# The second attention and the mixture of experts in one block, with two norms inside the attention's last steps, and another order of the projections' VectorE work

## The diff under test

The attention takes the code of the experts' block in (`behind`), so that each engine runs on into it without the end of a block. Weights are loaded and split while the attention runs. Heads of chunks 0 to 2 are loaded as soon as they are stored; the norm after the attention and the one ahead of the experts run for these three chunks between the attention's last ten quarter steps, with squares and shifts on VectorE; those of chunk 3 run between the first expert steps. In both projections VectorE subtracts the high part first in a step, not last; in the second attention's all values are cleaned before the first maximum. `load_z`, `turn_z`, `up`, `down` and the gate's functions do what they did, with other waits and banks. The core of the diff:

```diff
+
+    def square_on_dve(self, dve, c):
+        dve.wait_ge(self.centred, c + 1)
+        d = self.d[:, self.at[c]]
+        dve.tensor_tensor(self.sq[:, self.at[c]], d, d, ALU.mult).then_inc(self.squared, 1)
+
+    def add_shift_on_dve(self, dve, c):
+        dve.wait_ge(self.scaled, c + 1)
+        dve.tensor_scalar(self.dst[:, self.at[c]], self.d[:, self.at[c]], self.shift(c * CHUNK // SEQ), None, ALU.add)\
+           .then_inc(self.shifted, 1)
...
@@ -603,6 +601,11 @@
 
     def step_on_dve(self, dve, t):
         k, val = self.k, self.val
+        s = self.at(t, 4 if self.rotary else 1)
+        if s is not None:
+            dve.wait_ge(self.hi_done, s + 1)
+            dve.tensor_tensor(val[:, s, :], val[:, s, :], self.of(self.part[0], s), ALU.subtract)\
+               .then_inc(self.rest1, 1)
         s = self.at(t, 0)
         if self.rotary and s is not None:
             dve.wait_ge(self.exped, s + 1)
@@ -622,11 +625,6 @@
             dve.wait_ge(self.cosined, s + 1)
             dve.tensor_tensor(val[:, s, :], self.bank[2], self.sin[:, self.pos(s)], ALU.mult)\
                .then_inc(self.swap_drained, 1)
-        s = self.at(t, 4 if self.rotary else 1)
-        if s is not None:
-            dve.wait_ge(self.hi_done, s + 1)
-            dve.tensor_tensor(val[:, s, :], val[:, s, :], self.of(self.part[0], s), ALU.subtract)\
-               .then_inc(self.rest1, 1)
 
     def clean_values(self, dve, c):
...
@@ -738,6 +731,13 @@
         def at_rows(p, rows):
             return slice(TILE_ROWS * p, TILE_ROWS * p + rows)
 
+        if behind:
+            own = Core()
+            own.exp_done, own.ring_free, own.evacuated, own.stored = exp_done, ring_free, evacuated, operands.stored
+            own.ring_entries, own.halves, own.quarters, own.z_stored = len(order), HALVES, LAST, z_stored
+            early.close()
+            then = behind(ctx, own)
+
         block = ctx.enter_context(nc.Block())
 
...
@@ -780,11 +781,17 @@
                 if it + RING < UNITS:
                     sp.wait_ge(exp_done, GROUP * STEPS * (it + 1))
                     operands.load(sp, it + RING)
+                if behind and it == 0:
+                    then.load_weights(sp)
                 if causal and it:
                     store_z(it - 1)
+                if behind and it in (3, 5, 7):
+                    then.load_z(sp, it // 2 - 1)
             if causal:
                 store_z(UNITS - 1)
-                sp.wait_ge(z_stored, 16 * GROUP * UNITS)
+            if behind:
+                then.load_z(sp, CHUNKS - 1)
+                then.on_sp(sp)
 
         @block.tensor
...
@@ -881,10 +888,12 @@
             proj.norm_on_pe(pe)
             for t in range(2, proj.LAST):
                 proj.step_on_pe(pe, t)
-            for c in range(CHUNKS):
-                proj.turn_values(pe, c)
-                lead(first[2 * c:2 * c + 2])
-            lead(first[2 * CHUNKS:])
+            proj.turn_values(pe, 0)
+            proj.turn_values(pe, 1)
+            lead(first[0:2])
+            proj.turn_values(pe, 2)
+            proj.turn_values(pe, 3)
+            lead(first[2:])
             proj.scores_may_begin(pe)
             pe.wait_ge(operands.ones_set, 16 * 2 * RING)
             for g in range(LAST):
@@ -899,8 +908,14 @@
                 if g:
                     values(g - 1)
                 extras(entries(g))
+                if behind:
+                    then.tail_on_pe(pe, g)
             values(LAST - 1)
+            if behind:
+                then.last_variance(pe)
             turn(UNITS - 1)
+            if behind:
+                then.on_pe(pe)
 
         @block.scalar
         def _(act):
@@ -925,7 +940,11 @@
                     act.activation(probs[:, g % PB, h, :], st_bank[e % 3], ACT.Exp, scale=scale).then_inc(exp_done, 1)
                     if i == 0 and g % SEQ_TILES == 1 and g > SEQ_TILES:
                         take_sums(g // SEQ_TILES - 1)
+                if behind:
+                    then.tail_on_act(act, g)
             take_sums(HALVES - 1)
+            if behind:
+                then.on_act(act)
 
         @block.vector
         def _(dve):
@@ -951,7 +970,8 @@
                 dve.wait_ge(ring_ready, e + 1)
                 if n + 1 == UNITS:
                     dve.wait_ge(ring_free, e)
-                tile = ring[e % 2].rearrange("p (t h c) -> p t h c", t=SEQ_TILES, c=32)
+                tile = last_turn if behind and n + 1 == UNITS else ring[e % 2]
+                tile = tile.rearrange("p (t h c) -> p t h c", t=SEQ_TILES, c=32)
                 dve.reciprocal(rec[:, :, :], tile[:, :, :, HEAD_DIM]).then_inc(rec_done, 1)
                 dve.wait_ge(rec_done, n + 1)
                 out = k.att[:, :, n, :].rearrange("p t (h c) -> p t h c", c=HEAD_DIM)
@@ -975,8 +995,12 @@
                     dve.wait_ge(neg_cleared, 1)
             for c in range(CHUNKS):
                 proj.clean_values(dve, c)
-                work(first[2 * c:2 * c + 2])
-            work(order[2 * CHUNKS:])
+            work(order[:-1])
+            if behind:
+                then.tail_on_dve(dve)
+            turn(UNITS - 1)
+            if behind:
+                then.on_dve(dve)
 
         @block.gpsimd
         def _(pool):
@@ -1037,6 +1061,10 @@
                 if causal:
                     for t in range(SEQ_TILES):
                         mask(it, t)
+                        if behind and t == 3:
+                            then.split_weights(pool, it)
+            if behind:
+                then.on_pool(pool)
 
 
 class Lepe:
...
+def causal_block(nc, k, A, part, h, out):
+    with ExitStack() as a, ExitStack() as early:
         k.v_ch = a.enter_context(nc.sbuf_tensor("v_ch1", [P, TOK], F32))
-        k.v_tok = a.enter_context(nc.sbuf_tensor("v_tok1", [P, SEQ_TILES, UNITS, 32], F32))
-        k.att = a.enter_context(nc.sbuf_tensor("att1", [P, SEQ_TILES, UNITS, 32], F32))
...
+        operands = OperandRing(nc, k, "att1", early)
+        norm_of = (k.x, part(1, 1), part(1, 0))
+        attention(nc, k, "att1", 1.0 / float(np.sqrt(SEQ)), True, operands,
+                  lambda ctx, slots: Projection(nc, k, "plain", norm_of, h, A, False, operands, ctx, slots),
+                  behind=lambda ctx, own: heads_and_experts(nc, k, A, part, h, out, ctx, own, room), early=early)
...
+    def tail_on_pe(pe, g):
+        left = own.quarters - g
+        if left == 10:
+            turn_z(pe, 0)
+        if left == 9:
+            turn_z(pe, 1)
+            average3(pe, 0)
+        if left == 8:
+            average3(pe, 1)
+            turn_z(pe, 2)
+        if left == 7:
+            n3.variance(pe, 0)
+            n3.variance(pe, 1)
+            average3(pe, 2)
+        if left == 6:
+            n3.variance(pe, 2)
+        if left == 4:
+            n3.spread_inverse(pe, 0)
+            n3.spread_inverse(pe, 1)
+        if left == 3:
+            n3.spread_inverse(pe, 2)
+            average4(pe, 0)
+        if left == 2:
+            average4(pe, 1)
+            average4(pe, 2)
+        if left == 1:
+            n4.variance(pe, 0)
+            n4.variance(pe, 1)
+
+    def last_variance(pe):
+        n4.variance(pe, 2)
+
...
+        for c in range(3):
+            n4.spread_inverse(pe, c)
+        gate_logits(0)
+        up(0)
+        for n in range(STEPS):
+            if n + 1 < STEPS:
+                up(n + 1)
+            if n == 1:
+                average3(pe, 3)
+            if n == 2:
+                turn_weights(0)
+                n3.variance(pe, 3)
+            if n == 3:
+                n3.spread_inverse(pe, 3)
+            if n == 5:
+                n4.spread_inverse(pe, 3)
+            if n == 6:
+                gate_logits(1)
+            g = gate_at(n, 8, 6)
+            if g:
+                turn_weights(g)
+            down(n)
+            if n == 0:
+                turn_z(pe, 3)
+            if n == 3:
+                average4(pe, 3)
+            if n == 4:
+                n4.variance(pe, 3)
+            g = gate_at(n, None, 1)
+            if g:
+                gate_logits(g)
+
+    def tail_on_act(act, g):
+        if own.quarters - g == 5:
+            for c in range(3):
+                n3.root(act, c)
+        if own.quarters - g == 1:
+            for c in range(3):
+                n4.root(act, c)
+
...
+    def split_weights(pool, it):
+        if it == 1:
+            for stored in own.stored:
+                pool.wait_ge(stored, 16 * 2 * TERMS)
+            pool.wait_ge(weights_loaded, 16 * 2)
+            pool.tensor_copy(w1_high[:, :, :], w1).then_inc(w1_split, 1)
+            pool.wait_ge(w1_split, 1)
+            low_part(pool, w1_low[:, :, :], w1, w1_high[:, :, :]).then_inc(w_split, 1)
+        if it == 2:
+            pool.tensor_copy(w2_high[:, :, :, :], w2).then_inc(w2_split, 1)
+            pool.wait_ge(w2_split, 1)
+            low_part(pool, w2_low[:, :, :, :], w2, w2_high[:, :, :, :]).then_inc(w_split, 1)
+        if it == 3:
```

(149 more changed lines are left out.)

789 lines of the change are left out of this document (334 added, 455 removed).

## The program it belongs to

```python
h = _layernorm(x, axis=-1) * (1 + ca) + sa
x = x + ga * _L1_attn_ref(h, ...)      # p = softmax(q k / sqrt(s)) * triu; out = norm(h + p v) * gamma + beta
h = _layernorm(x, axis=-1) * (1 + cb) + sb
x = x + gb * _L1_ffn_ref(h, ...)
...
for r in range(4):
    logits = cur @ Wg[r] + bg[r]       # the two best of four experts, softmax of their logits
    hmid = gelu(einsum('nh,ehf->enf', cur, W1) + b1[:, None, :])
    y = einsum('enf,efh->enh', hmid, W2) + b2[:, None, :]
    cur = cur + einsum('ne,enh->nh', cw, y)
```

## Baseline

| | |
|---|---|
| median of 3 runs | 1780.4 us (1779.31 to 1783.44) |
| profiled execution | 1784.86 us, span 1783.1 us |
| TensorE matmul busy | 1555.6 us, 87% |
| VectorE busy | 1349.5 us, 76% |
| ScalarE busy | 1193.9 us, 67% |
| GpSimd busy | 623.2 us, 35% |
| mean granted TensorE clock | 0.928 of full speed |

### Profiler output for the unedited kernel

One profiled execution on the slowest core, in us unless ns is written; L12 is line 12 of the kernel. 1 busy time (PEld: TensorE's weight loads), 2 busy tenths in 40 slices (PEclk: granted clock), 3 DMA queues, 4 the chain that ended last, 5 costly groups with the idle time before them and its releaser, 6 DMA issues. The chain is left out here.

```text
span 1783.1 us, 29420 instructions
## 1 busy us (share of the span) xinstructions
PE 1555.6 (87%) x11136; PEld 856.1 (48%) x11136; DVE 1349.5 (76%) x1876; ACT 1193.9 (67%) x2314; POOL 623.2 (35%) x510
## 2 busy tenths in 40 slices
PE   6699999996589886898985999999966799999998
PEld 4122222222457663576641233333324688878886
DVE  3799999981777456775446999999915499999996
ACT  4368888885377742777551787788763577787776
POOL 2710000000577542775230122222213255555554
PEclk9689999998599987999995899999997799999999
DMA  2320110001011100111003201110011111111111
GB/s 75 106 89 20 31 24 19 1 2 51 25 31 31 50 1 18 31 31 31 4 20 94 90 20 28 32 26 6 5 19 60 35 50 43 48 43 48 43 47 53
DMA packets 68284, 66.05 MB, mean 37 GB/s; under 512 B 40840, under 2 KB 44296, under 8 KB 67632
## 3 DMA queue, kind: packets, MB, share of 16 engines
q1 hardware_dynamic: 67504, 61.94, 13.1%
q10 hardware_dynamic: 576, 2.16, 0.3%
q0 software_dynamic: 64, 0.07, 0.0%
HBM read 40.85 MB, written 14.81 MB: 31 GB/s over the span
## 5 line engine op out<-in xcount | busy, mean ns | idle before, releaser
L936 DVE TENSOR_REDUCE att_neg_max<-psum 128x1 f32<-128x1024 f32 x512 | 600.6, 1218 | 46.8 <-PE psum L803 42.6
L925 ACT ACTIVATE att_probs<-psum 128x512 f32<-128x512 f32 x1024 | 532.3, 604 | 142.4 <-PE psum L835 139.9
L803 PE MATMUL psum<-att_k_op,att_q_op 48*128 48x512 bf16 x1024 | 339.2, 406 | 20.3 <-DVE att_neg_max L936 11.9
L835 PE MATMUL psum<-att_q_op,att_k_op 50*128 50x512 bf16 x1024 | 314.3, 387 | 25.2 <-ACT att_probs L925 25.1
L2033 ACT ACTIVATE moe_hidden<-psum,moe_b 128x512 f32<-128x512 f32 x256 | 167.4, 690 | 83.5 <-PE psum L76 83.3
L835 PEld LDWEIGHTS psum<-att_q_op,att_k_op 50*128 50x128 bf16 x1024 | 78.0, 94 | 272.7 <-ACT att_probs L925 218.3
L69 DVE TENSOR_TENSOR moe_hidden_low<-moe_hidden,moe_hidden_high 128x512 fp32r<-128x512 f32 x192 | 203.8, 1108 | 5.4 <-ACT moe_hidden_high L2039 5.3
L853 PE MATMUL psum<-att_probs,att_v 128*32 128x512 f32 (+2 forms) x1664 | 203.2, 558 | 2.9 <-ACT att_sums L911 2.8
L1020 POOL TENSOR_TENSOR att_diag<-att_probs,att_triangle 128x512 f32<-128x512 f32 x64 | 81.0, 1266 | 278.0 <-PE psum L856 172.6
L2094 POOL TENSOR_TENSOR moe_hidden_low<-moe_hidden,moe_hidden_high 128x512 fp32r<-128x512 f32 x64 | 93.6, 1462 | 169.7 <-ACT moe_hidden_high L2039 169.7
L803 PEld LDWEIGHTS psum<-att_k_op,att_q_op 48*128 48x128 bf16 x1024 | 73.7, 95 | 126.1 <-DVE att_neg_max L936 101.5
(11 more groups left out here) (254 smaller groups left out, 2851.5 us busy)
## 6 DMA issues: line engine op xcount, KB each, us to landing
moe_spread_weights<-gate_rows SPq DMA_DIRECT2D x64, 256.0 KB, 3.2
wl_v_shift<-wl_v SPq DMA_DIRECT2D x62, 128.0 KB, 2.2
att_q_op<-qk_parts SPq DMA_DIRECT2D x32, 192.0 KB, 3.3
att_k_op<-qk_parts SPq DMA_DIRECT2D x32, 192.0 KB, 4.3
qk_parts<-att_hi SPq DMA_DIRECT2D x12, 256.0 KB, 4.0
qk_parts<-att_hi SPq DMA_DIRECT2D x12, 192.0 KB, 2.9
att_q_op<-att_neg_rows SPq DMA_DIRECT2D x128, 2.0 KB
qk_parts<-att_mid SPq DMA_DIRECT2D x8, 256.0 KB, 3.2
```

The source lines that it names most:

```text
L803: mm = pe.matmul(buf[:, half * CHUNK:(half + 1) * CHUNK], q_op[it % RING][at_rows(p, MAX_ROW), j, t * P:(t + 1) * P], k_op[it % RING][at_r ...
L835: pe.matmul(st_bank[e % 3], k_op[it % RING][at_rows(p, MAX_ROW + 2), j, t * P:(t + 1) * P], q_op[it % RING][at_rows(p, MAX_ROW + 2), j, ha ...
L925: act.activation(probs[:, g % PB, h, :], st_bank[e % 3], ACT.Exp, scale=scale).then_inc(exp_done, 1)
L936: dve.tensor_reduce(neg[:, t, 2 * p + j:2 * p + j + 1], ring[e % 2], AX.X, ALU.max, negate=True).then_inc(ring_free, 1)
```

## Timing with the edit

Faster: a run takes 1.6% less time than it did.

The kernel after took 1752.45 us (median of four executions, 1752.13 to 1752.73), the kernel before 1781.5 us (four executions, 1779.31 to 1783.44). The ratio is 0.9842, interval 0.9825 to 0.9858: 29 us faster. The forecast was 50, and 1752.45 us lies just beyond the slow end of its range, 1713 to 1752.

The account below looks back on a forecast made before the run. The prediction took waits as the limit: ScalarE's on VectorE in the projection, VectorE's pace before the second attention's scores, and norms running alone before the experts. 6 + 11 + 33 = 50 us, so 1730 us, range 1713 to 1752.

Parts of the forecast that it names:

- the projection's order: First attention's projection loop: subtracting first on VectorE ends ScalarE's 2.29 us wait, step 4.6 to about 3.3 us; 6 us gained.
- the cleanings: Second attention, ahead of the first score: three later cleanings no longer stand between VectorE's maxima and delay scores; 11 us gained.
- the seam between attention and experts: From attention's last turn to the fifth expert step: norms of three chunks moved into the tail; 1391 instead of 1424, 33 us.
- The norms' pieces in the tail: Attention's tail: some fifteen pieces cost TensorE about 15 us, 5 filling idle; last turn read 14 us later, near 1342 us.
- The forecast of 1349 us: First expert step: about 7 us of last norm steps remain behind the last turn, so up(0) starts near 1349 us.
- The start of the experts: From up(0) through the fourth up and third down: gate weights and fourth chunk still load it; 49 us shrink to about 42.
- The slower case: Attention's tail: norm steps hold scores until VectorE answers, the 47 us chain merely moves in; about 1788 us, slower chance 0.04.

## Afterwards

### Why the prediction was right in kind and too large

The measured gain was 29 us (1781.5 to 1752.45); 50 had been forecast, in three terms: 6 for the projection's order, 11 for the cleanings, 33 for the seam between attention and experts. Two steps failed: the first term came to 1.6 us, and the third was closed at up(4), the first matmul of the fifth expert step, behind which 17.7 us of the lead reached there were lost again.

**The main cause.** With the two new orders alone, the projections' and the cleanings', the kernel took 1770.19 us, so they give 12 to 13 us and the joined block the other 17.7. The joined block pays because the first expert step no longer waits for two things. One is the trip of the heads through memory: with all heads loaded behind the last store, and the norms run behind the attention, the kernel took 1766.5 us, 11.5 more than the 1754.96 us of the kernel whose norms stand there too but whose heads are loaded early. The other is the fourth chunk, whose heads are stored last: with its norms put ahead of the first expert step the kernel took 1770.77 us, 18.3 more than the kernel after and no better than the orders alone. (The two don't add up: each was taken from a different kernel, and the second brings back a trip of heads too, for which TensorE waits 5.56 us.) That the norms of the other three chunks run *among* the scores is hardly part of it: behind the scores, the kernel took 1754.96 us, 2.5 more. That the experts' weights are loaded and split earlier was not tried by itself; but the kernel with the fourth chunk ahead has this too, and took no less than the orders alone.

**The cleanings ahead of the maxima: right, and the right size.** The term was 11 us, since VectorE's maxima set the pace ahead of the first score. That score moved from 983.66 to 970.77 us, and 11.3 us of that arose behind the projections.

**The projection's order: the wait was found, its worth was not.** The step was that a loop without ScalarE's wait of 2.29 us for VectorE falls from 4.6 to 3.3 us, 6 us in all. VectorE's subtraction no longer holds ScalarE, but ScalarE then waits 2.13 us in each step for GpSimd's first operation, VectorE is busy throughout, the loop takes 4.43 us, and both projections together gave 1.6. VectorE's two products there rose from 0.88 and 0.68 us to 1.75 and 1.64, because they now run beside GpSimd's operations. The starts and ends look like turns: GpSimd's first operation of the step runs to 48.66 us and VectorE's first product ends 0.55 us later, GpSimd's second to 50.22 and VectorE's second product ends 0.55 us later. The kernel before bears this out: the one product there that began while GpSimd ran, at 56.61 us, took 1.75 us instead of 0.68, and it too ended 0.55 us after GpSimd's. The Trainium skill ("SBUF — State Buffer", section "SBUF: two separate sides") says that VectorE and GpSimd share a pair of ports as an exclusive lock, which a VectorE operation with two inputs in SBUF also contends for. The trace agrees with that in kind; no run here took GpSimd out of the loop. The forecast had priced the shorter step with durations of rows that had GpSimd idle or nearly done beside them.

**The seam: 33 forecast, 17.7 measured.** The forecast followed it in three steps: the attention's tail, the start of the first expert step, and the steps up to up(4).

The norms' pieces in the tail were to cost TensorE 15 us, of which 5 would fill idle time, so the last turn, behind which the attention's last heads are stored, would be read 14 us later. It was read 25.5 us later, beside the tail's old length. TensorE's idle time is a wait inside a quarter step, for the first exponential; the pieces stand behind the values, at the step's end, and so fill none of it (5.0 us before, 6.1 after). And the engine ran at half its clock from about 1304 to 1321 us, an estimated 7.3 us lost. With the heads that VectorE waited for loaded earlier, the clock fell all the same, and the kernel took 1751.92 us: that wait was neither the cause nor worth much. With the pieces behind the scores the tail kept its full clock, and the norms ran at half clock for part of their time instead.

So up(0), the first matmul of the first expert step, came later than forecast. The forecast of 1349 us was counted in the times of the kernel before, without the gain of the other two terms; the measured 1346.42 plus the 12.8 us by which the maxima ended earlier is 1359.3 counted that way. The 10 us between them are the tail's 11.5 too many, less 1.8 since only 5.2 us of norm steps remained behind the last turn, where 7 had been expected.

The start of the experts, 49 us from up(0) to up(4), was to shrink only to about 42. It shrank to 27.3, much more than forecast, and at up(4) the kernel after was 50 us ahead, 37 of it from the seam: close to the 33 of the forecast, but by luck, since a tail that was 10 us too slow and a start that was 15 us too fast made up for each other.

The sum ended there, and this is the step that failed: over the next steps 17.7 us were given back. (That the joined block's gain is the same figure is chance.) The largest piece is 8.9 us between up(4) and up(5): the gate's weights go through memory, the first weighing waits 8.15 us for them, and the fourth chunk's inverse stands behind it in VectorE's order, so that TensorE idles 5.33 us before it. The memory trip had not vanished, it had moved from ahead of up(4) to behind it: the kernel before waits 8.15 us for it too. With the fourth chunk's norms left out the kernel took 1746.09 us, so they cost about 6 us (3 to 11 by its single executions); but most of the loss stayed (5.8 of the 8.9 us at this place), since TensorE then waits for other VectorE work that stands behind the same trip, for up to 2.38 us at a time. Another 4.7 us go between up(9) and up(10), where TensorE waits 2.43 us for the weights of the gate's second half and its matmuls then run at 0.63 instead of 0.39 us. They are lost with the fourth chunk's norms in place (4.7 us), left out (4.6) or put ahead (4.4); that the gate's new place sets this loss is argued and wasn't tried. No run took the gate's trip through memory away, so its share of the 17.7 us is open.

**The slower case**, that the norm chain merely moves into the tail and holds the scores (1788 us), was half right in its mechanism: the tail did grow by 25.5 us, and hiding the norms there gained almost nothing. It was wrong on the outcome, since what paid was elsewhere.

### What to carry to other kernels

When work is moved across a seam, follow the lead until it stops changing: here it was 50 us at the fifth expert step and 32 us at the end, and among what was lost is the wait for the gate's weights, which came back behind the point at which the sum was closed. Before pricing idle time as filled, look at where in the in-order stream it lies; work put at the end of a step can't fill a wait in the middle of it. And to let the consumer start on the chunks that are ready was worth far more here (18.3 us) than to hide the producer's last work under other work (2.5).

### What the runs showed of the hardware that had not been expected

- TensorE's granted clock fell to half, the 1.2 GHz level, behind a stretch in which its longest wait was 1.23 us: in windows of 4 us from 1294 us on it was busy 2.30 and 3.34 us before the fall and 4.00 in the window in which it fell. With VectorE's wait of 4.10 us taken away it was busy 3.53 and 3.81 us in the first two, and the clock fell in the third all the same. What it ran there were the norms' float32 matmuls between scores and values. In the profiled execution without the fourth chunk's norms, whose tail is the same code, the clock fell about 6 us earlier, and up(0) came 5.5 us later. Why the clock fell there was not settled.
- A VectorE float32 operation on 128x512 elements went from 0.68 to 1.64 us beside GpSimd, so a loop whose idle time is removed can stay as long as it was.
- A change of ScalarE's table to the square root in the middle of the attention cost 1.28 us, and the first root started at 1314.86, 0.01 us after the load. The Trainium skill ("ScalarE: Activation LUTs", section "What ACT_TABLE_LOAD costs") gives about 1.28 us for the load, with which the trace agrees, and about 1.38 us more for a drain, of which this trace shows nothing between the rows: the last exponential before it ended at 1313.54 and the load began at 1313.57.
